# Attention in a macaron block: PSUM banks for the row maxima by a running number, the shift transposed in two strips, VectorE's program written out

## The chip, the cores and the metric

The kernel runs on one core of one Trainium2 chip. The metric is the device time of one execution in microseconds (us); for the kernel before it is the median of three runs.

## The reference

The input is 4 sequences of 2048 tokens with 256 features in fp32. It goes through half a feed-forward block with a router gate, then attention, then half the same feed-forward block again, each with a layer norm ahead and a residual sum behind. The change touches attention alone, with 16 heads of 16 features and rotary position codes on q and k:

```
scores = einsum('bhqd,bhkd->bhqk', q, k) * 16 ** -0.5
attn   = softmax(scores, axis=-1)
ctx    = einsum('bhqk,bhkd->bhqd', attn, v)
```

## The kernel before

The program has three phases, one after the other: projection (the first half block, q, k and v), attention, and output (the output projection and the second half block). q and k are split into three bf16 parts each, and six pairs of parts are stacked on 96 rows, so that one bf16 matmul over 96 rows sums the products to nearly fp32. Four heads form a group; there are 16 groups, and 4 chunks of 512 queries in each, which makes 64 **passes** (`PASSES`).

**The score matmuls** of a pass (line 1069) compute scores with 128 keys on the partitions and 512 queries along the row, four heads at a time in 16 key blocks (`KB`). A softmax needs each query's maximum taken off first. In this layout the maximum would have to be taken over partitions, so it is put into the matmul: three more rows of the stack, 96 to 98, hold minus the maximum (the **shift**), in three bf16 parts, against ones on the other side. ScalarE then takes exp out of PSUM (line 1112), and the value matmuls (line 1029) sum the context in one bank, `acc`, with a column of ones for the sum of the softmax.

**The row maxima** are worked out ahead from a second product with the queries on the partitions. A **unit** (line 1012) is 128 queries of one head against 512 keys: four matmuls that fill four strips of 32 columns side by side. VectorE reduces each unit to one maximum per query (line 1139). A pass has 64 units: 16 pairs of head and query tile, by 4 pieces of keys.

**The shift.** When a pass's 64 reductions are done, VectorE takes the maximum over the four pieces, negated (line 1142). GpSimd splits it into three bf16 parts, 48 columns of `shift_parts`, a 128x128 tile whose other columns are zero (lines 990 to 998). TensorE transposes that tile (line 1020, `turn`); VectorE copies 48 rows of the result to `shift_t` (line 1128, `turned`); SP sends these by 12 small DMAs to rows 96 to 98 of `q_stack` (line 933).

**Banks.** PSUM has eight banks of 128 x 512 fp32. The scores have four, the context one, and three (`NM`) are left for the units and the transposed shift. A pass has `NU` = 65 **places**: 64 units and, at place 6 (`TURN`), the transpose of the shift of the pass before. Place p of every pass uses bank p modulo 3 (`bank_of`, line 871). Pass 0 has no place 6. The semaphore `user_s` counts what TensorE has put into these banks, `freed_s` what VectorE has taken out. `done` (line 874) says which count a place reaches, and `bank_free` (line 882) the count of `freed_s` that a place must see before TensorE may write its bank.

**The order on TensorE** is written out for all 64 passes. A step m goes over the 16 key blocks of pass m, and in each block: the scores of two heads, a unit, the scores of the other two, a unit, the value matmuls of the block before, two units (lines 1073 to 1085). The transpose goes with the unit behind it and is not counted as one. The units in step m belong to later passes: places 28 to 64 of pass m + 1, then places 0 to 27 of pass m + 2 (`AHEAD`, line 1056). So 37 units end one pass, and place 0 of the next is the 38th, the one behind the second scores of the tenth block; place 5 is the first of the two units behind a value product, then the transpose, then place 7 as the second. All units of pass 0 and the first 27 of pass 1 run ahead of step 0.

**The order on VectorE** is pass by pass, place by place (`pass_max`): a wait for the unit, the reduction; at place 6 the copy. At the end come a wait for its own last reduction and the small reduction of line 1142; the next pass begins with a wait for that. Passes 0 and 1 are written out, the others run in a loop of 31 rounds with two passes each, in which the semaphore values are worked out from the loop's count (line 1145).

Of the kernel before, what the change touches and what calls it, by code (L numbers as in the profile page):

```python
# [8 lines left out]
BF16 = mybir.dt.bfloat16  # L9
F32R = mybir.dt.float32r  # L10
X = mybir.AxisListType.X

P = 128
# [12 lines left out]
QUAD = 4  # L26
# [3 lines left out]
VW = 32  # L30
PARTS = 3
# [3 lines left out]
SR = HD * len(Q_PART)  # L35
# [6 lines left out]
def wait(eng, sem, value):  # L42

    if not (isinstance(value, int) and value <= 0):
        eng.wait_ge(sem, value)
# [771 lines left out]
def attention_phase(nc, phase, w, qk_dram, v_dram, ctx_dram):  # L817
    def sb(name, shape, dt=F32):
        return phase.enter_context(nc.sbuf_tensor("b_" + name, shape, dt))

    def sem(name):
        return phase.enter_context(nc.semaphore("b_" + name))

    SLOT = QUAD * SEQ
    ident_b = sb("ident_b", [P, P], BF16)
    q_stack = sb("q_stack", [STACK, RING * SLOT], BF16)
# [4 lines left out]
    PAIRS = QUAD * TT  # L831
    KP = SEQ // CH
    UNITS = PAIRS * KP
    maxes = sb("maxes", [P, PAIRS, KP])
# [3 lines left out]
    shift_parts = sb("shift_parts", [P, P], BF16)  # L838
    shift_t = sb("shift_t", [PARTS * PAIRS, P], BF16)
    banks = phase.enter_context(nc.psum_tensor("b_banks", [P, 8, CH], F32))  # L840
    acc = banks[:, QUAD, :]
    NM = 3
    PASSES = GROUPS * QC

    TURN = 6
    NU = UNITS + 1
# [12 lines left out]
    user_s = sem("max_bank_ready")  # L859
    freed_s = sem("max_bank_freed")  # L860
# [7 lines left out]
    ROWS = PARTS * QUAD * 16  # L868
    PLACES = (3, 7, 13)

    def bank_of(place):
        return banks[:, QUAD + 1 + place % NM, :]

    def done(n, place):

        if isinstance(n, int) and n == 0:
            return place + 1 if place < TURN else place
        if isinstance(n, int) and n == PASSES:
            return n * NU
        return n * NU + place  # L880

    def bank_free(n, place):

        first = isinstance(n, int) and n == 0
        before = [p for p in range(place) if p % NM == place % NM and not (first and p == TURN)]
        if isinstance(n, int) and n == PASSES:
            return n * NU - 1
        if before:
            return done(n, before[-1])
        return 0 if first else done(n - 1, max(p for p in range(NU) if p % NM == place % NM))  # L890


    def slot_of(n):
        return ((n // QC) % RING) * SLOT

    with nc.Block() as block:
# [103 lines left out]
        @block.tensor  # L1000
        def _(pe):
            pe.wait_ge(ident_s, 2)

            def unit(n, place, slot, at):

                pair, piece = divmod(place - (place > TURN), KP)
                j, tile = divmod(pair, TT)
                qat = at + j * SEQ + tile * P
                kat = slot + j * SEQ + piece * CH
                wait(pe, freed_s, bank_free(n, place))  # L1010
                for c in range(QUAD):
                    last = pe.matmul(bank_of(place)[VW * c:VW * (c + 1), :], q_stack[0:SR, qat + VW * c:qat + VW * (c + 1)],  # L1012
                                     k_stack[0:SR, kat:kat + CH], start=True, stop=True)
                last.then_inc(user_s, 1)

            def turn(n):

                pe.wait_ge(parts_s, n)
                pe.wait_ge(freed_s, bank_free(n, TURN))
                pe.transpose(bank_of(TURN)[:, 0:P // 2].bitcast(BF16), shift_parts[:, :], ident_b[:, :]).then_inc(user_s, 1)  # L1020

            def add_values(m, kb):

                if kb == 0:
                    wait(pe, ctx_s, m)
                if kb % 4 == 0:
                    pe.wait_ge(v_s[kb // 4], (m // QC + 1) * 16)
                for j in range(QUAD):
                    last = pe.matmul(acc[VW * j:VW * (j + 1), :], v_sb[:, kb, j, :], probs[:, kb % 2, j, :],  # L1029
                                     start=(kb == 0), stop=(kb == KB - 1))  # L1030
                last.then_inc(pv_s, 1)

            def places(n, first, end):

                if isinstance(n, int) and n == PASSES:
                    return [(n, TURN, None, None)] if first <= TURN < end else []
                slot, at = slot_of(n), slot_of(n) + (n % QC) * CH
                return [(n, place, slot, at) for place in range(first, end) if place != TURN or not (isinstance(n, int) and n == 0)]

            def users(todo, count):  # L1040

                while count and todo:
                    n, place, slot, at = todo.pop(0)
                    if place == TURN:
                        turn(n)
                    else:
                        count -= 1
                        if place == 0:
                            pe.wait_ge(stack_s, (n // QC + 1) * LOADS)
                        unit(n, place, slot, at)  # L1050

            def step(m):

                todo = []
                if not (isinstance(m, int) and m + 1 >= PASSES):
                    todo = places(m + 1, AHEAD, NU) + places(m + 2, 0, AHEAD)
                if isinstance(m, int) and m == 0:
                    pe.wait_ge(ones_s, 1)
                pe.wait_ge(rows_s, (m + 1) * ROWS)
                kslot = slot_of(m)  # L1060
                qslot = kslot + (m % QC) * CH

                def scores(kb, half):

                    for j in (2 * half, 2 * half + 1):
                        kat = kslot + j * SEQ + kb * P
                        qat = qslot + j * SEQ
                        for c in range(QUAD):
                            last = pe.matmul(banks[VW * c:VW * (c + 1), j, :], k_stack[:, kat + VW * c:kat + VW * (c + 1)],  # L1069
                                             q_stack[:, qat:qat + CH], start=True, stop=True)  # L1070
                    last.then_inc(score_s, 1)

                for kb in range(KB):
                    s = m * KB + kb
                    wait(pe, exp_s, 2 * s - 1)
                    scores(kb, 0)
                    users(todo, 1)
                    wait(pe, exp_s, 2 * s)
                    scores(kb, 1)
                    users(todo, 1)  # L1080
                    if kb:
                        add_values(m, kb - 1)
                    elif not (isinstance(m, int) and m == 0):
                        add_values(m - 1, KB - 1)
                    users(todo, 2)

                users(todo, 1)
            users(places(0, 0, NU), NU)
            users(places(1, 0, AHEAD), NU)
            for m in range(PASSES):  # L1090
                step(m)
            pe.wait_ge(exp_s, 2 * PASSES * KB)
            add_values(PASSES - 1, KB - 1)
# [29 lines left out]
        @block.vector  # L1123
        def _(dve):
            def turned(n):
                dve.wait_ge(user_s, done(n, TURN))
                wait(dve, rows_s, (n - 1) * ROWS)
                dve.tensor_copy(shift_t[:, :], bank_of(TURN)[0:PARTS * PAIRS, 0:P // 2].bitcast(BF16)).then_inc(freed_s, 1)

            def pass_max(n):  # L1130
                wait(dve, shift_s, n)
                for place in range(NU):
                    if place == TURN:
                        if not (isinstance(n, int) and n == 0):
                            turned(n)
                        continue
                    pair, piece = divmod(place - (place > TURN), KP)
                    dve.wait_ge(user_s, done(n, place))
                    dve.reduce_max(maxes[:, pair, piece:piece + 1], bank_of(place), axis=X).then_inc(freed_s, 1)  # L1139
                dve.wait_ge(freed_s, done(n, NU - 1))  # L1140
                wait(dve, parts_s, n)
                dve.tensor_reduce(shift[:, :], maxes[:, :, :], X, ALU.max, negate=True).then_inc(shift_s, 1)  # L1142
            pass_max(0)
            pass_max(1)
            with dve.Fori(1, PASSES // 2) as half:
                for part in range(2):
                    pass_max(2 * half + part)
            turned(PASSES)


# [257 lines left out]
```

## Time and profile before

| | |
|---|---|
| median of three runs | 4063.53 us (4063.47 to 4068.38) |
| profiled execution, its own time | 4061.91 us |
| span of its trace | 4059.1 us |
| mean granted TensorE clock | 0.978 |
| TensorE matmul busy | 3863.0 us (95%) |
| VectorE busy | 3504.8 us (86%) |
| ScalarE busy | 2581.4 us (64%) |

The trace is of one execution. Its span runs from the first to the last instruction, and the execution's own time is some 3 us longer. Attention lies between 748.5 us (the first unit) and some 3510 us. Busy times of TensorE count matmuls that overlap in the array once; a matmul's listed duration covers its way through the array and is longer than the time by which it holds back the next.

### The profile page before, as it was taken

The page shows a single profiled execution, that of the slowest core. Times are in us where ns is not written, and L with a number is a line of the kernel's source. Part 1 is how long each engine was busy: PE and PEld are TensorE (multiplying, and loading weights), DVE is VectorE, ACT ScalarE, POOL GpSimd, SP SyncE. Part 2 cuts the span into 40 slices and gives each one's busy share as a digit, 9 for nine tenths or more (in the row PEclk, how much of TensorE's full clock was granted, in tenths as well). Part 3 has the DMA queues.
Part 4 walks back from the last instruction along what each step waited for, and adds up shares of the span by engine and source line. Part 5 has one row for each costly group of instructions (what it writes and reads, how often), then busy time and mean ns, then how long its engine had stood idle before and what let it go on. Part 6 is the DMA issues. An engine that isn't in the chain of part 4 may idle for free. (4 is left out here: it accounts for less than half of the span.)

```text
span 4059.1 us, 119823 instructions
## 1 busy us (share of the span) xinstructions
PE 3863.0 (95%) x48128; PEld 2222.9 (55%) x48128; DVE 3504.8 (86%) x6453; ACT 2581.4 (64%) x3018; POOL 568.0 (14%) x971
## 2 busy tenths in 40 slices
PE   7998997699999999999999999999999999799999
PEld 6777776144444444444444444444444444388888
DVE  6888887699999999999999999999999999267775
ACT  4444442077777777777777777777777777555444
POOL 3566666200000000000000000000000000011111
PEclk9999998599999999999999999999999999899999
DMA  2333232421111111111111111111111000121121
GB/s 97 105 101 104 95 115 80 72 42 33 31 36 33 32 34 31 36 33 32 34 31 36 33 32 35 31 36 33 32 35 31 23 18 10 40 71 64 62 67 37
DMA packets 160140, 196.05 MB, mean 48 GB/s; under 512 B 22304, under 2 KB 122272, under 8 KB 159776
## 3 DMA queue, kind: packets, MB, share of 16 engines
q1 hardware_dynamic: 159776, 190.31, 17.8%
q8 instruction: 337, 5.52, 0.6%
q14 instruction: 27, 0.22, 0.0%
HBM read 113.98 MB, written 75.50 MB: 47 GB/s over the span
## 5 line engine op out<-in xcount | busy, mean ns | idle before, releaser
L1139 DVE TENSOR_REDUCE b_maxes<-b_banks 128x1 f32<-128x512 f32 x4096 | 2550.5, 683 | 178.3 <-PE b_banks L1012 66.3
L1112 ACT ACTIVATE b_probs<-b_banks 128x1024 f32<-128x1024 f32 x2048 | 1984.2, 1021 | 771.8 <-PE b_banks L1069 766.1
L1012 PE MATMUL b_banks<-b_k_stack,b_q_stack 96*32 96x512 bf16 x16384 | 1496.5, 385 | 56.7 <-DMA b_k_stack<-qk_dram 40.4
L1069 PE MATMUL b_banks<-b_q_stack,b_k_stack 99*32 99x512 bf16 x16384 | 1271.1, 380 | 2.3 <-ACT b_probs L1112 2.3
L1029 PE MATMUL b_banks<-b_probs,b_v 128*32 128x512 f32 x8192 | 1072.9, 593 | 0.6 <-ACT b_probs L1112 0.6
L1012 PEld LDWEIGHTS b_banks<-b_k_stack,b_q_stack 96*32 96x32 bf16 x16384 | 485.1, 95 | 931.9 <-issue 376.5
L1069 PEld LDWEIGHTS b_banks<-b_q_stack,b_k_stack 99*32 99x32 bf16 x16384 | 488.9, 97 | 405.5 <-ACT b_probs L1112 21.7
L990 POOL TENSOR_TENSOR b_shift_parts<-b_shift,b_one 128x16 bf16<-128x16 f32 x64 | 14.2, 222 | 2629.2 <-DVE b_shift L1142 2629.2
L1029 PEld LDWEIGHTS b_banks<-b_probs,b_v 128*32 128x32 f32 x8192 | 273.6, 111 | 182.6 <-ACT b_probs L1112 1.6
L192 PE MATMUL a_banks<-w_w_hi,a_hT_hi 128*128 128x256 f32 x512 | 147.2, 288 | 4.4 <-DVE a_hT_lo L320 4.1
L192 PE MATMUL c_banks<-w_w_hi,c_hT_hi 128*128 128x256 f32 x512 | 146.3, 286 | 2.1 <-issue 2.1
L192 PE MATMUL c_banks<-w_w_lo,c_hT_hi 128*128 128x256 f32 x512 | 145.0, 283 | 0.0
L192 PE MATMUL c_banks<-w_w_hi,c_hT_lo 128*128 128x256 f32 x512 | 145.0, 283 | 0.0
L192 PE MATMUL a_banks<-w_w_hi,a_hT_lo 128*128 128x256 f32 x512 | 144.3, 282 | 0.0
L192 PE MATMUL a_banks<-w_w_lo,a_hT_hi 128*128 128x256 f32 x512 | 144.1, 281 | 0.0
L320 DVE TENSOR_TENSOR c_hT_lo<-c_hidden,c_hT_hi 128x512 fp32r<-128x512 f32 x128 | 88.4, 691 | 62.1 <-ACT c_hidden L313 62.1
L256 ACT ACTIVATE c_xnT_hi<-c_banks 128x512 fp32r<-128x512 f32 x32 | 17.4, 596 | 178.9 <-PE c_banks L250 178.9
L311 ACT ACTIVATE a_hT_hi<-a_banks,w_b 128x512 fp32r<-128x512 f32 x128 | 88.2, 689 | 57.3 <-PE a_banks L192 52.0
L192 PE MATMUL a_banks<-a_xnT_hi,w_w_hi 128*128 128x512 f32 x256 | 110.0, 430 | 2.7 <-DVE a_top L341 1.4
L311 ACT ACTIVATE c_hT_hi<-c_banks,w_b 128x512 fp32r<-128x512 f32 x128 | 87.8, 686 | 37.9 <-PE c_banks L192 33.5
L320 DVE TENSOR_TENSOR a_hT_lo<-a_hidden,a_hT_hi 128x512 fp32r<-128x512 f32 x128 | 87.1, 683 | 26.5 <-ACT a_hidden L313 25.0
L192 PE MATMUL c_banks<-c_xnT_hi,w_w_hi 128*128 128x512 f32 x256 | 108.2, 423 | 0.2 <-ACT c_hidden L313 0.2
(171 smaller groups left out, 4179.4 us busy)
## 6 DMA issues: line engine op xcount, KB each, us to landing
qk_dram<-a_parts SPq DMA_DIRECT2D x16, 1536.0 KB, 5.9
b_q_stack<-qk_dram SPq DMA_DIRECT2D x96, 256.0 KB, 4.2
b_k_stack<-qk_dram SPq DMA_DIRECT2D x96, 256.0 KB, 4.2
v_dram<-a_v_sb SPq DMA_DIRECT2D x16, 1024.0 KB, 4.3
b_v<-v_dram SPq DMA_DIRECT2D x64, 256.0 KB, 4.0
ctx_dram<-b_ctx_sb SPq DMA_DIRECT2D x64, 256.0 KB, 3.1
c_raw<-ctx_dram SPq DMA_DIRECT2D x16, 1024.0 KB, 5.1
b_q_stack<-b_shift_t SPq DMA_DIRECT2D x768, 1.0 KB
```

The source lines that it names most:

```text
L192: last = pe.matmul(out, left(a, k), right(b, k), start=(n == 0), stop=(n == 3 * blocks - 1))
L256: act.activation(dst[0][:, k, :], f.tr[k], ACT.Copy).then_inc(sem, 1)
L311: act.activation(f.hT[0][:, b, :], f.up[b % 2], ACT.Gelu_apprx_tanh, bias=f.b1[:, b:b + 1]).then_inc(f.h_hi_s, 1)
L320: dve.tensor_tensor(f.hT[1][:, b, :], f.hidden[:, b % 2, :], f.hT[0][:, b, :].bitcast(F32), ALU.subtract).then_inc(f.h_lo_s, 1)
L990: pool.tensor_tensor(shift_parts[:, 0 * PAIRS:1 * PAIRS], shift[:, :], one[:, :], ALU.mult).then_inc(split_s, 1)
L1012: last = pe.matmul(bank_of(place)[VW * c:VW * (c + 1), :], q_stack[0:SR, qat + VW * c:qat + VW * (c + 1)], k_stack[0:SR, kat:kat + CH], st ...
L1029: last = pe.matmul(acc[VW * j:VW * (j + 1), :], v_sb[:, kb, j, :], probs[:, kb % 2, j, :], start=(kb == 0), stop=(kb == KB - 1))
L1069: last = pe.matmul(banks[VW * c:VW * (c + 1), j, :], k_stack[:, kat + VW * c:kat + VW * (c + 1)], q_stack[:, qat:qat + CH], start=True, st ...
L1112: act.activation(probs[:, kb % 2, 2 * half:2 * half + 2, :], banks[:, 2 * half:2 * half + 2, :], ACT.Exp, scale=SCORE_SCALE).then_inc(exp_ ...
L1139: dve.reduce_max(maxes[:, pair, piece:piece + 1], bank_of(place), axis=X).then_inc(freed_s, 1)
```

## The change

A running number `user` counts all users of the three banks over all passes. A user's bank is that number modulo 3, and it must wait for the user three before it. The transpose is done in two strips of 32 columns, which cover 64 of the tile's 128 columns (48 are needed). VectorE's 64 passes are written out, so that all its semaphore values are constants.

```diff
-    def bank_of(place):
-        return banks[:, QUAD + 1 + place % NM, :]
+    def user(n, place):
+
+        if n == 0:
+            return place - (place > TURN)
+        return n * NU - 1 + (place if n < PASSES else 0)
+
+    def bank_of(n, place):
+        return banks[:, QUAD + 1 + user(n, place) % NM, :]
 
     def done(n, place):
-
-        if isinstance(n, int) and n == 0:
-            return place + 1 if place < TURN else place
-        if isinstance(n, int) and n == PASSES:
-            return n * NU
-        return n * NU + place
+        return user(n, place) + 1
 
     def bank_free(n, place):
-
-        first = isinstance(n, int) and n == 0
-        before = [p for p in range(place) if p % NM == place % NM and not (first and p == TURN)]
-        if isinstance(n, int) and n == PASSES:
-            return n * NU - 1
-        if before:
-            return done(n, before[-1])
-        return 0 if first else done(n - 1, max(p for p in range(NU) if p % NM == place % NM))
+        return user(n, place) - NM + 1
...
                 pe.wait_ge(freed_s, bank_free(n, TURN))
-                pe.transpose(bank_of(TURN)[:, 0:P // 2].bitcast(BF16), shift_parts[:, :], ident_b[:, :]).then_inc(user_s, 1)
+                turned = bank_of(n, TURN)[:, 0:P // 2].bitcast(BF16)
+                for c in range(2):
+                    last = pe.transpose(turned[VW * c:VW * (c + 1), :], shift_parts[:, VW * c:VW * (c + 1)], ident_b[:, :])
+                last.then_inc(user_s, 1)
...
-            pass_max(0)
-            pass_max(1)
-            with dve.Fori(1, PASSES // 2) as half:
-                for part in range(2):
-                    pass_max(2 * half + part)
+            for n in range(PASSES):
+                pass_max(n)
             turned(PASSES)
```

In `unit`, `turned` and `pass_max` the calls of `bank_of` get the pass as well.

## Rows read from the trace of the kernel before

**Rows 1.** The page: engines' busy time and share; costliest groups of attention.

```profile
PE 3863.0 (95%) x48128; PEld 2222.9 (55%) x48128; DVE 3504.8 (86%) x6453; ACT 2581.4 (64%) x3018; POOL 568.0 (14%) x971
...
L1139 DVE TENSOR_REDUCE b_maxes<-b_banks 128x1 f32<-128x512 f32 x4096 | 2550.5, 683 | 178.3 <-PE b_banks L1012 66.3
...
L1012 PE MATMUL b_banks<-b_k_stack,b_q_stack 96*32 96x512 bf16 x16384 | 1496.5, 385 | 56.7 <-DMA b_k_stack<-qk_dram 40.4
L1069 PE MATMUL b_banks<-b_q_stack,b_k_stack 99*32 99x512 bf16 x16384 | 1271.1, 380 | 2.3 <-ACT b_probs L1112 2.3
L1029 PE MATMUL b_banks<-b_probs,b_v 128*32 128x512 f32 x8192 | 1072.9, 593 | 0.6 <-ACT b_probs L1112 0.6
```

**Rows 2.** Busy us by stretch: PE, PEld, DVE, ACT, POOL; granted clock, DMA share, GB/s.

```profile
2028.00:2054.00 26.00, 26.00 (x404) 13.22 (x400) 24.82 (x41) 19.85 (x22) 0.00 (x0) 1.00 0.16 32
```

**Rows 3.** Timeline, TensorE, where one pass's units end: start us, us, instruction, count.

```profile
2016.99 0.61 PE L1012 MATMUL b_banks<-b_k_stack,b_q_stack 96*32 96x512 bf16 x8
2017.43 0.61 PE L1069 MATMUL b_banks<-b_q_stack,b_k_stack 99*32 99x512 bf16 x8
2017.86 0.39 PE L1012 MATMUL b_banks<-b_k_stack,b_q_stack 96*32 96x512 bf16 x4
2018.08 0.61 PE L1069 MATMUL b_banks<-b_q_stack,b_k_stack 99*32 99x512 bf16 x8
2018.87 0.40 PE L1012 MATMUL b_banks<-b_k_stack,b_q_stack 96*32 96x512 bf16 x4 [0.18 <-DVE b_maxes L1139]
...
2022.54 0.40 PE L1012 MATMUL b_banks<-b_k_stack,b_q_stack 96*32 96x512 bf16 x4
2022.88 0.23 PE L1020 MATMUL b_banks<-b_ident_b,b_shift_parts 128*128 128x128 bf16 x1
2023.06 0.40 PE L1012 MATMUL b_banks<-b_k_stack,b_q_stack 96*32 96x512 bf16 x4
2023.29 0.61 PE L1069 MATMUL b_banks<-b_q_stack,b_k_stack 99*32 99x512 bf16 x8
2023.74 0.40 PE L1012 MATMUL b_banks<-b_k_stack,b_q_stack 96*32 96x512 bf16 x4
...
2024.62 1.03 PE L1029 MATMUL b_banks<-b_probs,b_v 128*32 128x512 f32 x8
2025.48 0.60 PE L1012 MATMUL b_banks<-b_k_stack,b_q_stack 96*32 96x512 bf16 x8
...
2027.22 0.60 PE L1029 MATMUL b_banks<-b_probs,b_v 128*32 128x512 f32 x4
```

**Rows 4.** Timeline, VectorE, pass after pass; the last row is six passes on.

```profile
2019.36 0.22 DVE L1142 TENSOR_REDUCE b_shift<-b_maxes 128x16 f32<-128x64 f32 x1
2019.92 3.76 DVE L1139 TENSOR_REDUCE b_maxes<-b_banks 128x1 f32<-128x512 f32 x6 [0.34 <-DVE b_shift L1142]
2023.60 0.21 DVE L1128 COPY b_shift_t<-b_banks 48x128 bf16<-48x128 bf16 x1
...
2061.70 0.22 DVE L1142 TENSOR_REDUCE b_shift<-b_maxes 128x16 f32<-128x64 f32 x1
2062.05 3.98 DVE L1139 TENSOR_REDUCE b_maxes<-b_banks 128x1 f32<-128x512 f32 x6
...
2273.22 0.22 DVE L1142 TENSOR_REDUCE b_shift<-b_maxes 128x16 f32<-128x64 f32 x1
```

**Rows 5.** Timeline, VectorE, single reductions: places 62 to 64; then place 4.

```profile
2017.44 1.89 DVE L1139 TENSOR_REDUCE b_maxes<-b_banks 128x1 f32<-128x512 f32 x3
...
2022.32 0.68 DVE L1139 TENSOR_REDUCE b_maxes<-b_banks 128x1 f32<-128x512 f32 x1
```

**Rows 6.** Timeline, VectorE, the written-out passes 0 and 1.

```profile
749.20 38.58 DVE L1139 TENSOR_REDUCE b_maxes<-b_banks 128x1 f32<-128x512 f32 x64 [39.75 <-PE b_banks L1012]
787.82 0.22 DVE L1142 TENSOR_REDUCE b_shift<-b_maxes 128x16 f32<-128x64 f32 x1
788.07 3.68 DVE L1139 TENSOR_REDUCE b_maxes<-b_banks 128x1 f32<-128x512 f32 x6
```

**Rows 7.** The page: instruction packets (MB, share); the quickest listed transfer's landing.

```profile
q8 instruction: 337, 5.52, 0.6%
...
ctx_dram<-b_ctx_sb SPq DMA_DIRECT2D x64, 256.0 KB, 3.1
```

More of the change, by code:

```diff
@@ L1010, in unit @@
                 wait(pe, freed_s, bank_free(n, place))
+                bank = bank_of(n, place)
                 for c in range(QUAD):
-                    last = pe.matmul(bank_of(place)[VW * c:VW * (c + 1), :], q_stack[0:SR, qat + VW * c:qat + VW * (c + 1)],
+                    last = pe.matmul(bank[VW * c:VW * (c + 1), :], q_stack[0:SR, qat + VW * c:qat + VW * (c + 1)],
                                      k_stack[0:SR, kat:kat + CH], start=True, stop=True)
@@ L1127, in turned @@
                 wait(dve, rows_s, (n - 1) * ROWS)
-                dve.tensor_copy(shift_t[:, :], bank_of(TURN)[0:PARTS * PAIRS, 0:P // 2].bitcast(BF16)).then_inc(freed_s, 1)
+                dve.tensor_copy(shift_t[:, :], bank_of(n, TURN)[0:PARTS * PAIRS, 0:P // 2].bitcast(BF16)).then_inc(freed_s, 1)
             def pass_max(n):
@@ L1138, in pass_max @@
                     dve.wait_ge(user_s, done(n, place))
-                    dve.reduce_max(maxes[:, pair, piece:piece + 1], bank_of(place), axis=X).then_inc(freed_s, 1)
+                    dve.reduce_max(maxes[:, pair, piece:piece + 1], bank_of(n, place), axis=X).then_inc(freed_s, 1)
                 dve.wait_ge(freed_s, done(n, NU - 1))
```

## The prediction

> **What bounds the kernel now.** I read the page first, for the stage. TensorE is busy 95% of the span, VectorE 86%, and the attention phase holds most of it: 4096 row-maximum reductions and the three groups of matmuls of lines 1012, 1069 and 1029 [rows 1]. The page's chain of waits ends in the output phase and says nothing of attention, so I went on by stretches. In 26 us from the middle of a pass TensorE is busy 26.00 us, VectorE 24.82, ScalarE 19.85, at a granted clock of 1.00, the upper of its two levels (2.4 GHz) [rows 2]. TensorE is the bound there, with VectorE close behind.
>
> The order of TensorE shows what a step is made of [rows 3]. A group of four strip matmuls of 512 columns holds it 0.22 us (eight start 0.43 or 0.44 us before the next line's), the value matmuls 0.86 us (2025.48 less 2024.62). Four score groups, four units and the values are 8 x 0.217 + 0.86 = 2.60 us, which is also what the rows give from one value product to the next (2024.62 to 2027.22). Sixteen steps are 41.60 us.
>
> A pass takes more: from 2019.36 to 2273.22 there are six passes, 42.31 us each [rows 4]. So 0.71 us per pass are lost, and rows 3 show where. **At the wrap:** the unit at 2018.87 (place 0 of the next pass) should have followed the scores of 2018.08 after 0.43 us, at 2018.51; it comes 0.36 late, waiting for a reduction. Its bank, by place modulo 3, is that of place 63, the last unit but one; all other units come three after the last user of their bank. **At the turn:** from the unit at 2022.54 to the transpose are 0.34 us, from there to the next unit 0.18; without a transpose it would be 0.22, so it costs 0.30. The unit of place 8 (2023.74) is some 0.02 late. That sums to 0.68 to 0.70 of the 0.71.
>
> **The change, part by part.**
>
> *Running bank number.* Place 0 now takes the bank of place 62, and every user has three between. I count from the start of unit 62 on TensorE (2016.99 [rows 3]). Its reduction starts at +0.45 (2017.44 [rows 5]) and lasts 0.68, so the bank is free at +1.13, and place 0 comes up on TensorE at +1.52. The 0.36 goes. What is late next is the question, because VectorE no longer gets that pause. It has reductions 62, 63, 64 to do, which end at +2.34 (1.89 for three [rows 5]), then the maximum over pieces at +2.37 (2019.36 [rows 4]), and only then the next pass.
>
> *VectorE unrolled.* From the start of that small reduction to the next pass's first row maximum the loop takes 0.35 us inside its body and 0.56 across its jump (2061.70 to 2062.05; 2019.36 to 2019.92 [rows 4]). Between passes 0 and 1, which are already written out before the loop, it takes 0.25 (787.82 to 788.07 [rows 6]). That is the nearest row for the new program, and I take 0.25 for all passes; the ends are 0.25 and 0.56. Inside a pass nothing is gained: the loop's reductions already follow each other at the pace of the written-out ones, which is (38.58 - 0.69) / 63 = 0.60 us [rows 6]; five of them, from 0 to 4, take 4 x 0.60 + 0.69 = 3.09.
>
> So places 0 to 4 of the next pass are reduced from +2.37 + 0.25 = +2.62 to +5.71. I check each wait that TensorE meets. Place 3 needs place 0's reduction (+3.31) and comes at +3.47; place 4 needs place 1's (+3.91), comes at +4.12; place 5 needs place 2's (+4.51), comes at +5.20; the transpose needs place 3's (+5.11), comes at +5.42. All in time. But the transpose itself takes a bank of the three, so place 7, the unit behind it, needs place 4's reduction. That ends at +5.71, and a matmul that waits starts 0.05 later (a reduction of 0.68 from 2022.32 ends at 2023.00 [rows 5], the unit starts at 2023.06 [rows 3]): **+5.76**. TensorE's own work brings place 7 up at two steps and one group, 5.20 + 0.22 = +5.42, plus whatever the transpose takes. A pass now loses 5.76 - 5.42 = **0.34 us** instead of 0.69. Place 8 follows at +6.41 at the earliest and needs place 5's reduction (start +5.65, end 6.34, matmul 6.39): just in time.
>
> *Two strips.* It follows that the strips are worth nothing as long as they cost under 0.34 us: the wait of place 7 covers them. They leave two 32-column weight loads and two 128-column matmuls instead of one each, 128 more instructions in all. Bounds: nothing, or twice the 0.30 of today if each strip stops the array as the full transpose does; a quarter of a 0.22 group, 0.06, is nearest by shape (other 128*32 work runs beside its neighbours [rows 1, 3]), and I take that. Nobody waits for the result sooner: the copy starts 0.49 us after the transpose has ended (2022.88 + 0.23 to 2023.60 [rows 3, 4]). On this part the Trainium skill (TensorEngine Tiling, Key Properties) says that a change of tiling mode drains the array. The trace agrees with a drain on both sides of the 128*128 transpose, the 0.30; taken by itself the rule would put a further 0.24 us a pass, 15 us, on the strips, where the chain of rows gives them nothing.
>
> *Everything else.* The semaphores count the same numbers as before, so SP's and POOL's programs wait as they did. ScalarE has 6 us in 26 to spare [rows 2]. The units of passes 0 and 1 ahead of the first step run at VectorE's pace (0.60 [rows 6]), so they gain nothing; nor do the last two steps, which have no pass to wrap into.
>
> **Sum.** 62 wraps lie in steps with TensorE as the bound (steps 0 to 61): 62 x (0.69 - 0.34) = 21.7, say 22 us. The profiled execution took 4061.91 us, so 4039.9; the median of the runs shown is 1.6 above it, which makes 4041.5.
>
> **The rivals.**
>
> *Both losses go entirely.* If place 7 didn't wait, only the strips' 0.06 would be left: 62 x 0.63 = 39 us, 4024.5. This is where the drain rule would lead. For it: VectorE's pace of 0.60 leaves 0.20 per step. Against it: the chain of rows 3 to 6 to +5.76, in which every term is a measured one.
>
> *The loop's hand-over stays.* If the wait of 0.35 is in the semaphore and not in the loop's registers, a pass loses 0.44: 62 x 0.25 = 15.5, 4048. For it: only one boundary speaks against it, that at 787.82 [rows 6], ahead of the first step, where TensorE has no scores and values between its units.
>
> *The strips drain one by one.* Then the turn takes 0.60, above the 0.34: 62 x 0.09 = 5.6, 4058. Against it: score, unit and value matmuls of 99, 96 and 128 rows in 32-column strips follow each other without a gap [rows 3].
>
> *The wait moves in full.* If the reductions of the next pass come a further 0.35 late, by a term that I don't see, place 7 loses what place 0 did: 4063.5, no change.
>
> *Slower: VectorE's program has to be fetched.* Place: the straight code of VectorE, some 4096 reductions with a wait each and 5 to 6 more per pass, 8,500 instructions. TensorE's 81,920 matmuls and weight loads of this phase [rows 1] stand beside 5.52 MB of instruction packets of 16.4 KB [rows 7], 67 bytes each at most; VectorE's come to 0.57 MB, 35 packets. Price: if each came late by as much as the quickest transfer listed takes to land, 3.1 us [rows 7], less the 0.2 that VectorE has per step, 35 x 2.9 = 101 us: 4143. It decides from 22 / 35 + 0.2 = 0.83 us per packet on, where the gain is eaten. Against it: TensorE's own written-out program shows no idle time at ten times the rate [rows 2], and 64 written-out reductions run through at 0.60 [rows 6].
>
> **How the numbers follow.** Forecast 0.64; both losses gone 0.08; hand-over stays 0.11; strips drain 0.06; wait moves 0.04; slower 0.07. The forecast alone spans 4036 to 4047, for 0.05 us either way on the chain (3 us) and some 2 us of scatter. With the hand-over (4048) and the draining strips (4058) that is 0.81; the low end gets 3 us more for strips and banks that do a little better than the chain. So 4033 to 4058. A measurement of this kernel can tell about 0.2%, 8 us: faster by more are the forecast, the first rival and the second, 0.83; within 0.2% the third and fourth, 0.10; slower 0.07.
>
> **What would show it.** In the changed kernel's trace six passes should take 251.8 us (41.96 each); the unit behind the second score groups at the wrap should follow after 0.43; from the unit of place 5 to that of place 7 should be 0.56 us, ended by a reduction; from the small reduction to the next 0.25 in every pass; and inside a pass 2.60 a step still. I am wrong if place 7 shows no wait, if the strips themselves take over 0.34, or if VectorE shows gaps that no semaphore ends.

## The result, and the profile after

The changed kernel takes 4041.8 us (median of four runs, 4037.9 to 4044.0). The kernel before took 4065.95 us beside it. The ratio is 0.9937, 95% interval 0.9921 to 0.9952: 0.6% faster. The forecast was 4041.5 us. The profiled execution took 4042.08 us, its span is 4040.3 us.

By stretch, both kernels: up to the first unit, from there to the last value matmul, and the rest. The columns are those of [rows 2].

```profile
0.00:748.50 748.50, 615.78 (x3744) 530.08 (x3744) 575.83 (x1221) 314.86 (x506) 430.31 (x523) 0.95 0.33 101
748.50:3507.20 2758.70, 2736.91 (x41024) 1235.49 (x41024) 2567.93 (x4224) 2014.94 (x2111) 70.33 (x320) 0.99 0.14 31
3507.20:4059.10 551.90, 510.33 (x3360) 457.32 (x3360) 361.02 (x1008) 251.56 (x401) 67.36 (x128) 0.97 0.18 62
```

```profile
0.00:752.10 752.10, 618.57 (x3744) 533.03 (x3744) 575.79 (x1221) 315.15 (x506) 430.68 (x523) 0.95 0.34 101
752.10:3487.20 2735.10, 2717.84 (x41088) 1198.33 (x41088) 2561.22 (x4224) 2014.60 (x2111) 70.23 (x320) 0.99 0.14 32
3487.20:4040.30 553.10, 510.43 (x3364) 457.32 (x3360) 360.85 (x1008) 251.84 (x401) 67.34 (x128) 0.97 0.19 61
```

Attention is 23.6 us shorter. Projection and output, which the change does not touch, happen to be 3.6 and 1.2 us longer in this execution; so the two spans differ by 18.8 us only, and the medians by 24.

The timeline of TensorE where one pass's units end, in the changed kernel (the stretch of [rows 3], some other pass; 1007, 1067, 1027 and 1017 are the lines of units, scores, values and transpose now):

```profile
2093.69 0.61 PE L1007 MATMUL b_banks<-b_k_stack,b_q_stack 96*32 96x512 bf16 x8
...
2094.77 0.61 PE L1067 MATMUL b_banks<-b_q_stack,b_k_stack 99*32 99x512 bf16 x8
2095.21 0.39 PE L1007 MATMUL b_banks<-b_k_stack,b_q_stack 96*32 96x512 bf16 x4
2095.43 1.03 PE L1027 MATMUL b_banks<-b_probs,b_v 128*32 128x512 f32 x8
2096.28 0.61 PE L1007 MATMUL b_banks<-b_k_stack,b_q_stack 96*32 96x512 bf16 x8
...
2098.88 0.39 PE L1007 MATMUL b_banks<-b_k_stack,b_q_stack 96*32 96x512 bf16 x4
2099.10 0.22 PE L1017 MATMUL b_banks<-b_ident_b,b_shift_parts 128*32 128x128 bf16 x2
2099.44 0.40 PE L1007 MATMUL b_banks<-b_k_stack,b_q_stack 96*32 96x512 bf16 x4
2099.67 0.61 PE L1067 MATMUL b_banks<-b_q_stack,b_k_stack 99*32 99x512 bf16 x8
2100.10 0.39 PE L1007 MATMUL b_banks<-b_k_stack,b_q_stack 96*32 96x512 bf16 x4
```

The first row is places 62 and 63. Place 0 (2095.21) now follows the second scores after 0.44 us, where it took 0.79 in [rows 3]: the wrap's wait is gone. The strips follow the unit of place 5 after 0.22, so nothing drains ahead of them. But from place 5 to place 7 there are 0.56 us (2098.88 to 2099.44), 0.34 more than a unit takes; place 7 starts 5.75 us after unit 62. Place 8 (2100.10) is on time behind its scores.

VectorE in the changed kernel, pass after pass; the last row is six passes on from the first:

```profile
2054.15 0.22 DVE L1140 TENSOR_REDUCE b_shift<-b_maxes 128x16 f32<-128x64 f32 x1
2054.40 3.72 DVE L1137 TENSOR_REDUCE b_maxes<-b_banks 128x1 f32<-128x512 f32 x6
...
2305.68 0.22 DVE L1140 TENSOR_REDUCE b_shift<-b_maxes 128x16 f32<-128x64 f32 x1
```

Six passes take 251.53 us, 41.92 each (251.8 was forecast; [rows 4] gave 42.31). The hand-over is 0.25. And the reduction that place 7 waits for, that of place 4:

```profile
2098.71 0.68 DVE L1137 TENSOR_REDUCE b_maxes<-b_banks 128x1 f32<-128x512 f32 x1
```

It ends at 2099.39, and place 7 starts 0.05 us later.

### The profile page after: what moved, and what is told of

Its sections match the earlier page's. It is cut to its first block and busy times, and to the rows that moved or that the text cites. A ratio compares the mean times of both kernels' runs of the same rounds, so it can differ in the third digit from the quotient of the medians.

```text
span 4040.3 us, 115858 instructions
## 1 busy us (share of the span) xinstructions
PE 3846.8 (95%) x48192; PEld 2188.7 (54%) x48192; DVE 3497.9 (87%) x6453; ACT 2581.6 (64%) x3018; POOL 568.2 (14%) x971
## 5 line engine op out<-in xcount | busy, mean ns | idle before, releaser
L1007 PEld LDWEIGHTS b_banks<-b_k_stack,b_q_stack 96*32 96x32 bf16 x16384 | 465.9, 95 | 938.7 <-DVE b_maxes L1137 420.3
L1067 PEld LDWEIGHTS b_banks<-b_q_stack,b_k_stack 99*32 99x32 bf16 x16384 | 471.0, 97 | 418.9 <-ACT b_probs L1110 22.3
```

What stands on the lines that cost most here:

```text
L1007: last = pe.matmul(bank[VW * c:VW * (c + 1), :], q_stack[0:SR, qat + VW * c:qat + VW * (c + 1)], k_stack[0:SR, kat:kat + CH], start=True, ...
```

## The experiments

The pass column is (start of the last small reduction less start of the second) / 62, from each trace; it leaves out the first step and the other two phases, which vary from run to run by some us. The time of the kernel before, and each time with an interval, is a median of several runs; the others are single runs. Each ratio is to runs of the kernel before made beside that kernel (medians 4064.5 to 4066.0 us).

| kernel | us | ratio to before, 95% | pass, us |
|---|---|---|---|
| before | 4065.95 | | 42.293 |
| changed | 4041.8 | 0.9937 (0.9921 to 0.9952) | 41.930 |
| full transpose | 4046.3 | 0.9946 (0.9929 to 0.9962) | 41.933 |
| two full transposes | 4041.3 | | 41.923 |
| loop of three passes | 4126.5 | 1.0151 (1.0134 to 1.0168) | 43.330 |
| loop of six passes | 4089.1 | | 42.675 |
| banks by place | 4066.2 | 1.0001 (0.9992 to 1.0011) | 42.279 |
| small reduction twice | 4052.8 | | 42.066 |
| transpose at place 9 | 4034.4 | 0.9923 (0.9907 to 0.9940) | 41.749 |
| place 9, full transpose | 4041.0 | 0.9943 (0.9927 to 0.9960) | 41.864 |

**The banks alone undone.**

```diff
-        return banks[:, QUAD + 1 + user(n, place) % NM, :]
+        return banks[:, QUAD + 1 + place % NM, :]
```

(with `done` and `bank_free` of the kernel before)

> The changed kernel with the banks by place modulo 3 again; the strips and VectorE's written-out program stay. Theory (the wrap's wait of 0.36 us comes back, and during it VectorE catches up, so neither the shorter hand-over nor the strips find a path to shorten; the strips' gain turns into waits of places 7 and 8): a pass of 42.25 us, 4063 us, as the kernel before. Rival (each part is worth something by itself: 0.10 to 0.31 of hand-over and 0.24 of drain): 62 x 0.4 = 25 us less, 4038 us.

No change against the kernel before. The timeline of TensorE of this kernel, first the wrap, then the turn:

```profile
2069.25 0.61 PE L1072 MATMUL b_banks<-b_q_stack,b_k_stack 99*32 99x512 bf16 x8
2070.04 0.40 PE L1012 MATMUL b_banks<-b_k_stack,b_q_stack 96*32 96x512 bf16 x4 [0.18 <-DVE b_maxes L1142]
...
2073.71 0.40 PE L1012 MATMUL b_banks<-b_k_stack,b_q_stack 96*32 96x512 bf16 x4
2073.93 0.23 PE L1022 MATMUL b_banks<-b_ident_b,b_shift_parts 128*32 128x128 bf16 x2
2074.10 0.40 PE L1012 MATMUL b_banks<-b_k_stack,b_q_stack 96*32 96x512 bf16 x4
2074.33 0.61 PE L1072 MATMUL b_banks<-b_q_stack,b_k_stack 99*32 99x512 bf16 x8
2074.91 0.40 PE L1012 MATMUL b_banks<-b_k_stack,b_q_stack 96*32 96x512 bf16 x4
```

The wrap's 0.36 is back. From place 5 to place 7 there are now 0.17 us beyond a unit's 0.22, instead of 0.30, and place 8 is 0.14 late instead of 0.02: what the strips save, place 8 gives back. The 0.17 is a wait too: place 4's reduction ends at 2074.05, 0.05 ahead of place 7. So the written-out program and the strips are worth nothing without the running number.

**The strips alone undone**, and then doubled.

```diff
-                turned = bank_of(n, TURN)[:, 0:P // 2].bitcast(BF16)
-                for c in range(2):
-                    last = pe.transpose(turned[VW * c:VW * (c + 1), :], shift_parts[:, VW * c:VW * (c + 1)], ident_b[:, :])
-                last.then_inc(user_s, 1)
+                pe.transpose(bank_of(n, TURN)[:, 0:P // 2].bitcast(BF16), shift_parts[:, :], ident_b[:, :]).then_inc(user_s, 1)
```

> The changed kernel with one 128x128 transpose again instead of the two strips. Theory (place 7 waits for place 4's reduction, which covers up to 0.34 us of transpose): nothing changes, 4042 us, a pass stays at 41.90 us; from the unit of place 5 to that of place 7 there are still 0.56 us, of which the transpose now takes 0.50 and the wait 0.06. Rival (the array's stop ahead of and behind a full transpose counts by itself): 0.24 us a pass more, 62 passes, 4057 us.

The pass is the same to 0.003 us; the medians of time, 4046.3 and 4041.8, differ within their intervals, and the profiled executions (4046.41 and 4042.08) differ outside these passes. The turn in this kernel:

```profile
2062.39 0.39 PE L1007 MATMUL b_banks<-b_k_stack,b_q_stack 96*32 96x512 bf16 x4
2062.71 0.23 PE L1015 MATMUL b_banks<-b_ident_b,b_shift_parts 128*128 128x128 bf16 x1
2062.95 0.40 PE L1007 MATMUL b_banks<-b_k_stack,b_q_stack 96*32 96x512 bf16 x4
```

From place 5 to place 7 there are 0.56 us, the same as with the strips.

```diff
+                pe.transpose(bank_of(n, TURN)[:, 0:P // 2].bitcast(BF16), shift_parts[:, :], ident_b[:, :])
                 pe.transpose(bank_of(n, TURN)[:, 0:P // 2].bitcast(BF16), shift_parts[:, :], ident_b[:, :]).then_inc(user_s, 1)
```

> The changed kernel (transpose at place 6) with two full 128x128 transposes, one behind the other, into the same place; the first is only there to take time. Theory (the wait of place 7 covers 0.34 us and no more): one full transpose takes 0.28 of it, so the second shows with what it takes less 0.06. A pass grows by between 0 and 0.24 us, for a second transpose of 0.06 (the same mode, no further stop) to 0.30 us (a stop each); place 7 then waits for no reduction. Rival (the place 7 wait starts when the transpose is done, so nothing is covered): a pass grows by the whole of the second.

```profile
2056.77 0.40 PE L1007 MATMUL b_banks<-b_k_stack,b_q_stack 96*32 96x512 bf16 x4
2057.10 0.23 PE L1015 MATMUL b_banks<-b_ident_b,b_shift_parts 128*128 128x128 bf16 x1
2057.17 0.22 PE L1016 MATMUL b_banks<-b_ident_b,b_shift_parts 128*128 128x128 bf16 x1
2057.33 0.40 PE L1007 MATMUL b_banks<-b_k_stack,b_q_stack 96*32 96x512 bf16 x4
```

Still 0.56. The second transpose starts 0.07 us behind the first: most of the price of a full transpose comes once for a row of them. That fits a price in the change to and from its tile shape, rather than in the transpose itself. It was at the low end of what was expected, so this run shows that two are covered, not where the cover ends.

**The hand-over.** Its part of the chain was tested from both sides: a longer one by code, and the loop.

```diff
+                dve.tensor_reduce(spare[:, n, :], maxes[:, :, :], X, ALU.max, negate=True)
                 dve.tensor_reduce(shift[:, :], maxes[:, :, :], X, ALU.max, negate=True).then_inc(shift_s, 1)
```

> The changed kernel with the small reduction over pieces done twice at each pass end, the first time into a tile that nobody reads; it adds 0.14 to 0.22 us to VectorE's hand-over. Theory (the hand-over lies on the path to place 7): a pass grows by just that, 0.14 to 0.22 us, and the time by 9 to 14 us, to 4051 to 4056 us; place 3 begins to wait too. Rival (VectorE has 0.2 us to spare in each step, over 2 us in a pass, and takes the extra there): 4042 us.

```profile
2061.85 0.22 DVE L1141 TENSOR_REDUCE b_spare<-b_maxes 128x16 f32<-128x64 f32 x1
2061.99 0.21 DVE L1142 TENSOR_REDUCE b_shift<-b_maxes 128x16 f32<-128x64 f32 x1
2062.23 3.68 DVE L1138 TENSOR_REDUCE b_maxes<-b_banks 128x1 f32<-128x512 f32 x6
```

The hand-over grows by 0.13 us (0.38 from 2061.85 to 2062.23, against 0.25), the pass by 0.136, and the time by 11. All of it shows, although VectorE of the changed kernel is idle for nearly 2 us of each pass (in five passes, from 2054.15 to 2263.78, it is busy 200.20 of 209.63 us).

```diff
-            for n in range(PASSES):
+            for n in range(4):
                 pass_max(n)
+            with dve.Fori(1, 21) as third:
+                for part in range(3):
+                    pass_max(3 * third + part + 1, part + 1)
```

(the loop alone; the second argument is a pass number that is known ahead and gives the bank)

> The changed kernel with VectorE's passes 4 to 63 in a loop of 20 rounds of three passes (the banks repeat after three passes). Theory (VectorE's hand-over from pass to pass lies on the path to place 7): 0.25 us become 0.35 inside a round and 0.56 over its jump, so a pass gets 0.10 longer twice and 0.31 once in three, 60 x 0.17 = 10 us: 4052 us. At the jump place 3 waits too. Rival (the loop's register work hides beside other work, as it did in the kernel before): 4042 us.

Slower than the kernel before by 1.5%, and 74 us above the forecast. Inside a round the passes mostly take 41.99 to 42.07 us; their hand-over is 0.10 longer, as expected. The jump is the surprise. 20 rounds have 19 jumps back, not the 20 of the forecasts. VectorE at one of them:

```profile
2091.15 0.22 DVE L1141 TENSOR_REDUCE b_shift<-b_maxes 128x16 f32<-128x64 f32 x1
2094.21 3.08 DVE L1138 TENSOR_REDUCE b_maxes<-b_banks 128x1 f32<-128x512 f32 x5 [2.84 <-issue]
```

2.84 us in which VectorE waits for nothing that the timeline shows; the loop of two passes in the kernel before lost 0.34 there [rows 4]. A looped pass has a register operation for each of its 64 reductions (3968 in the 62 looped passes of the kernel before, none in the changed one), so a round of two issues some 270 instructions and one of three some 400. The page's second queue of instruction packets, which had `q14 instruction: 27` in the kernel before, here has

```profile
q14 instruction: 124, 1.02, 0.1%
```

That pointed at the fetch of code after a jump back, and the next run was made to tell this from the loop's register work.

```diff
-            with dve.Fori(1, 21) as third:
-                for part in range(3):
-                    pass_max(3 * third + part + 1, part + 1)
+            with dve.Fori(1, 11) as sixth:
+                for part in range(6):
+                    pass_max(6 * sixth + part - 2, part + 4)
```

> The loop of three passes cost 4.3 us at each of its 20 jumps, with 2.8 us in which VectorE waits for nothing that the profile shows. Here passes 4 to 63 stand in a loop of 10 rounds of six. Theory (a jump back over more code than VectorE holds waits for the code to be fetched, once per jump): 10 jumps x 4.3 = 43 us, and 50 hand-overs of 0.35 instead of 0.25 us, 5 us, over 4042: 4090 us. Rival (the cost lies in the amount of code run in the loop, with its register work, not in the jump): 4126 us as in the loop of three.

4089 us: 9 jumps instead of 19, and 47 us above the changed kernel instead of 85. VectorE's waits between 1000 and 3400 us, first with the loop of three, then with that of six (engine, instruction, what it waited for: us in total, times, longest):

```profile
DVE b_maxes L1138 <- issue: 54.7, 19, 3.1
```

```profile
DVE b_maxes L1138 <- issue: 26.4, 9, 3.1
```

2.9 us a jump in both. The DMA queues name the cause. From 2091.2 to 2094.2 us, the standstill shown above, they moved

```profile
q14 instruction: 1, 0.01, 1.0%
```

and no other packet. So it is in all 28 standstills of the two loops: one packet of q14 begins 1.07 to 1.36 us after the small reduction has begun. No other hand-over of these two kernels has one, nor has any of the kernel before. So VectorE stands still while code is fetched; why this takes 2.8 us, with a packet that takes some 0.5, is not shown.

The jump costs more than the standstill. A pass with a jump takes 4.2 us more than one without in the loop of three (46.28 against 42.03 in the mean), 4.5 in the loop of six, and the longer hand-over is only 2.7 of it (3.06 less 0.35). The rest goes with TensorE's clock. First TensorE at the same jump; then two stretches, with the columns of [rows 2]:

```profile
2094.95 0.40 PE L1007 MATMUL b_banks<-b_k_stack,b_q_stack 96*32 96x512 bf16 x4 [2.50 <-DVE b_maxes L1138]
```

```profile
2092.00:2095.90 3.90, 1.40 (x29) 0.48 (x24) 1.69 (x3) 1.08 (x2) 0.66 (x3) 1.00 0.02 4
2095.90:2099.40 3.50, 3.50 (x34) 1.26 (x30) 2.68 (x6) 0.96 (x1) 0.00 (x0) 0.51 0.02 5
```

TensorE is idle for 2.50 us, and from 2095.90 to 2099.40 its granted clock is at the lower of its two levels (1.2 instead of 2.4 GHz). Three of the 19 passes with a jump have no such stretch and take 44.75 to 44.77 us; twelve have one like this and take 46.05 to 46.53; four have one twice as long and take 47.48 to 47.54. TensorE is idle for 2.5 to 2.8 us at all 19; why three of them keep the clock is not shown.

**A later place for the transpose.** The chain says that place 7's wait comes from the time that VectorE loses in the hand-over, which it makes up a step later.

```diff
-    TURN = 6
+    TURN = 9
```

> The changed kernel with the transpose at place 9 instead of 6, a step later, where VectorE has made up its lag of the hand-over. Theory: the unit behind the transpose is the first of its pair and needs place 7's reduction, long done; the next one, place 11, still waits about 0.1 us for place 8's. A pass loses 0.16 instead of 0.34 us: 41.73 us, 62 x 0.17 = 10.5 us less, 4031 us. Rival one (the wait goes with the transpose, whatever its place, since it always takes a bank): 4042 us. Rival two (the 12 small transfers leave 2.6 us later and the next step has to wait for them): slower than 4042 us, with idle time on TensorE at the start of a step.

4034.4 us, and a pass of 41.75: better than both kernels. The turn in this kernel, from the value matmuls to the next scores:

```profile
2098.32 1.03 PE L1027 MATMUL b_banks<-b_probs,b_v 128*32 128x512 f32 x8
2099.18 0.22 PE L1017 MATMUL b_banks<-b_ident_b,b_shift_parts 128*32 128x128 bf16 x2
2099.18 0.78 PE L1007 MATMUL b_banks<-b_k_stack,b_q_stack 96*32 96x512 bf16 x8
2099.79 0.61 PE L1067 MATMUL b_banks<-b_q_stack,b_k_stack 99*32 99x512 bf16 x8
```

From 2098.32 to 2099.79 there are 1.47 us; values and two units take 0.86 + 0.43. The turn costs 0.18. Place 11 sets it: it starts 0.05 us behind the end of place 8's reduction. What the strips would take without that wait is not shown. The small transfers did not come too late: the waits of TensorE and of its weight loads, from 1000 to 3400 us, name no transfer at all.

With one full transpose at place 9:

> The kernel with the transpose at place 9, with one 128x128 transpose instead of the strips. Theory (at place 9 the wait behind the transpose covers only some 0.1 us more than the strips take, so a full transpose of 0.28 to 0.30 us shows): a pass of 41.84 us against 41.73, 62 x 0.11 = 7 us above the strips at place 9, 4041 us. Rival (the strips are worth nothing anywhere): 4034 us. Rival two (they are worth the whole 0.24 us): 4049 us.

```profile
2060.48 1.04 PE L1024 MATMUL b_banks<-b_probs,b_v 128*32 128x512 f32 x8
2061.45 0.23 PE L1015 MATMUL b_banks<-b_ident_b,b_shift_parts 128*128 128x128 bf16 x1
2061.61 0.62 PE L1007 MATMUL b_banks<-b_k_stack,b_q_stack 96*32 96x512 bf16 x8
2062.05 0.61 PE L1064 MATMUL b_banks<-b_q_stack,b_k_stack 99*32 99x512 bf16 x8
```

The same stretch is 1.57 us: 0.11 ahead of the transpose (0.97 instead of 0.86), 0.16 from its start to the next unit, and no wait of place 11. The strips are worth 0.10 to 0.12 us a pass here, 6.6 us in the medians, where at place 6 they were worth nothing.

## Why the prediction was right

**The bound and the loss.** Steps of 2.60 us with TensorE full, and 0.71 us lost per pass at two places: confirmed, since the wrap's 0.36 came back when only the banks were undone. One reading was wrong and cost nothing: place 1, too, came two users after the last one of its bank, place 64, not three. That reduction ends at 2019.33 (2017.44 + 1.89 [rows 5]), and place 1, behind the value matmuls, starts some 0.6 us later, so it had no wait to lose.

**What is late next.** The chain through VectorE to place 7 gave +5.76 us after unit 62, so 0.34 us lost; it came at +5.75, 0.34 late. It waits for place 4's reduction and starts 0.05 behind it. The run with a lengthened hand-over passed all of its 0.13 on to the pass, which a resource with slack would not have done.

**The hand-over.** 0.25 us was taken from the one boundary that was written out already, and holds for the passes. The passes inside the rounds of both loops, with 0.35, mostly take 41.99 to 42.07, 0.06 to 0.14 more than the changed kernel's mean. The rival that put the 0.35 into the semaphore is out.

**The strips.** Worth nothing at place 6, by 0.003 us a pass, and for the reason given: the wait covers them. The drain that the Trainium skill states (TensorEngine Tiling, Key Properties) is in the trace of the full transpose at place 9, 0.11 us ahead of it and 0.16 from its start to the next unit, and the strips do remove it; but the 15 us that the rule alone would have given are only to be had where nothing else waits there, and even at place 9 only half of them.

**The size.** 62 x 0.35 = 22 us forecast; attention became 23.6 us shorter and the medians differ by 24. That the time itself was met within 0.3 us is luck in part: it was worked out from 4063.53 us, and beside the changed kernel the kernel before took 2.4 us more. The mean pass went from 42.293 to 41.930, 0.363, by 0.01 more than the sum. The passes of the kernel before come in two lengths, 42.24 and 42.34, those of the changed one mostly in 41.90 and, every third, 41.96; the chain explains neither, and why that is so stays open.

**The rival of fetched code** was priced too simply. Its 35 packets came close to the 32 further ones on q14 (59 instead of 27) by luck: a packet is half as big as taken, and so is the code, 0.26 MB (0.48 less 0.22) instead of 0.57. Straight code cost nearly nothing: these packets leave one trace at most, a hand-over of 0.43 instead of 0.25 us (from 1886.09 to 1886.52), once in 63 passes. But its price of about 3 us per late packet is close to the 2.8 to 3.1 us for which VectorE stands still at a jump back over 400 instructions. That bears on the change in another way than I had it: with banks that repeat after three passes, a loop must hold three, and that loop costs 4.2 us a jump, TensorE's slower clock included. Writing VectorE's program out was not a matter of 0.10 to 0.31 us a pass; against the loop that the new banks would have needed it is worth 85 us.

## What to carry to other kernels

When a ring of buffers is indexed by a position that starts over, look at the step over the end: a user there may come fewer steps behind the last user of its buffer than everywhere else, and may wait every time. Before pricing the removal of a wait, follow the engine that was waited for to its next hand-over, because it loses the pause as well; here 0.28 of a possible 0.63 us a pass went to a second user that takes a buffer of the same ring. A cost that a wait covers is worth nothing until the wait is moved: then the same two strips gave 7 us.

## What the runs showed of the hardware

Two full 128x128 transposes in a row cost 0.07 us for the second, where one by itself takes 0.11 ahead and 0.16 from its start to the next unit: most of the price comes once, which fits a price in the change between it and the work in strips. A jump back on VectorE costs 0.2 us more than going on where the round has some 270 instructions, and 2.8 to 3.1 us of standing still where it has 400 or 800, with one packet of code in each standstill; straight code of the same kind runs through. Held up by it, TensorE is idle for 2.5 to 2.8 us and behind most of these jumps runs for 3.4 us or twice that at the lower level of its clock, so that a pass with a jump is 4.2 to 4.5 us longer in the mean. An engine that is idle 5% of the time, as VectorE is here, can hold up another by all that is added to one stretch of its pass, here the 3.4 us from the small reduction to place 4.
